# ScalarE applies the second layer norm, attention output from f16 parts, first expert layer of image 1 made during the gate's work

## The chip, the cores and the metric

One core of a Trainium2 chip runs one kernel. Its engines work in parallel, each through its own queue in order: PE (TensorE: matmuls and transposes), DVE (VectorE), ACT (ScalarE), POOL (GpSimd), SP (issues DMAs). They meet at semaphores. The metric is the device time of one execution in microseconds.

## The reference, cut to what matters

```python
x = x + conv_experts(gn(x))          # 32 images of 96 channels x 784 pixels; 4 experts: relu(w1 x + b1), w2, + b2
                                      # weighted by which experts the top-2 gate ever picks
t = tokens(x)                         # 784 tokens of 96 channels
def attn(x):                          # 12 heads of 8; x = layernorm(t), eps 1e-5
    q, k, v = heads(x @ qkv_w + qkv_b);  q = q * d ** -0.5
    fk, fv = f(k), f(v)               # f(t) = t + 1 if t >= 0 else exp(t)
    A = einsum('bhdn,bhne->bhde', fk, fv) * gauss
    attn = A - lambda_full * A        # lambda_full from exp(sum(lk1*lv1)) - exp(sum(lk2*lv2)) + const
    return (q @ attn) @ proj_w + proj_b
t = t + attn(layernorm(t))
t = t + ffn(layernorm(t))             # W1 (384) and W2 as signs by groups, gelu between,
x = from_tokens(t)                    # both outputs scaled by the largest value of a group of 6 images
```

## The kernel before

**Gate, 0 to about 77 us.** x comes in by DMA in pieces of four images; group norm statistics and the gate of all images are made as they arrive, and the weights are prepared between them. Before the images start, `step(0, 0)` on PE (L1150 on) makes the first expert layer of image 0 tile by tile (`hidden`, three f16 products of two halves each), with filler matmuls between (`keep_busy`) while the gate's last parts pass over DVE.

**One step per image.** `step(m, r)` exists once on each engine, with i = 2m + r. The step works on three images at once: the experts and first norm of image i (`experts`), the attention of image i - 1 (`attend`), the second norm and first FFN layer of image i - 2 (`ffn`). Steps 0 to 3 are unrolled, 4 to 31 run in hardware loops or unrolled in the same order, and `last_attend` follows; then the second FFN layer of 30 images runs to the end. The order on each engine is written out by hand. In a middle step:
- PE: `hidden` of tiles 0 and 1, transposes of t2T to tokens (slot 3), `hidden` tile 2, `mix` tile 0 (f32, against hT), transposes of tok1 to channels (slot 0), `mix` tiles 1 and 2, keys and values in two parts (`kv`, L1105), transposes of tok2 to channels (slot 2), of t1cm to tokens, sum of keys times values (L1243), two FFN tiles, A times wq (L1255), St times projw (L1261), the third FFN tile, and the output, R times xh1T (L1267), f32.
- DVE: statistics of the second norm (L1517, L1524), the low part xh_lo (L1587), application of the second norm (L1530), t1cm (L1616), two feature maps (L1576), low part of big (L1624), mask (L1513), statistics of the first norm (L1517, L1524), two maxima of FFN tiles (L1536), t2T (L1647), the third maximum, application of the first norm (L1530).
- ACT: relu of tiles 0 and 1 (L777), tok2 out of PSUM (L763), relu of tile 2, xh_hi (L767), xh1T, the same in f32 (L771), two exponentials (L784), big (L808), tok1 (L763), St (L818), R (L820), and the norm of image i + 2 (L753, L756).
- POOL: waits for the first norm's application of image i, then the low part of xn (L579), then for each norm the variance plus eps (L606) and the power -1/2 (L609), seven columns at once, one for each chunk of 112 tokens.

`ln_mv` holds mean and variance of a chunk, `ln_rs` the root. `tok1` and `tok2` are normalised in place. kv_unit are scales of keys and values, made on one partition (`kv_row`) in the gate and spread by PE. `projb` is added by t2T's instruction. Am, St, R are the 96-wide matrices of the attention: mask times sum, times wq, times projw.

## Time and profile before

| | us |
|---|---|
| median of 3 runs | 785.99 (785.55 to 786.26) |
| the profiled execution, time | 787.79 |
| the profiled execution, span | 786.1 |
| mean granted clock of TensorE | 0.977 of full |

Busy shares of the span: PE 94%, DVE 85%, ACT 63%, PE's weight loads 61%, POOL 26%. The span runs from the first to the last instruction; the time has what lies around it too. DMA is heavy only in the first 66 us, when x comes in, and after 600 us.

A row of the timeline names the start, the duration, the engine, the line and what is written from what; xN means that N instructions are taken together. Consecutive instructions of one engine can overlap a little, so the durations of N add up to more than the row. On PE, an f32 matmul shows as two passes.

### The profile page before, as it was taken

What the parts mean: (1) busy time and instruction counts of PE and PEld (TensorE: products, weight loads), DVE (VectorE), ACT (ScalarE), POOL (GpSimd) and SP (SyncE); (2) the same over time, 40 slices, a digit from 0 to 9 for tenths busy, and PEclk for the clock granted to TensorE, in tenths of its full rate; (3) what the DMA queues carried; (4) which work ended last, traced back from release to release, by engine and by line L of the source; (5) the groups of instructions that cost most, each with busy time, mean ns of one, the idle gap of its engine ahead of it and who ended that gap; (6) DMA issues with size and microseconds to landing.
All of it is one profiled execution on the core that took longest, in us unless ns stands there. A gap on an engine that the chain in (4) does not pass through costs nothing.

```text
span 786.1 us, 15365 instructions
## 1 busy us (share of the span) xinstructions
PE 736.7 (94%) x4811; PEld 482.4 (61%) x4811; DVE 671.6 (85%) x2001; ACT 498.5 (63%) x701; POOL 202.7 (26%) x240
## 2 busy tenths in 40 slices
PE   6699799999999999999999999999999999999991
PEld 3365456666677666677666676666776565555550
DVE  3577379999899999899998999998999678999997
ACT  1544356566666566666666565665664698988980
POOL 2352122232322233322323322323222001121110
PEclk9889999999999999999999999999999999999996
DMA  9880011111111111111111111111110102654445
GB/s 211 185 197 1 17 31 46 33 33 46 31 31 46 31 32 45 31 31 46 31 46 31 31 43 34 31 46 31 31 31 15 31 1 31 126 88 60 62 62 123
DMA packets 17773, 41.40 MB, mean 53 GB/s; under 512 B 4663, under 2 KB 4949, under 8 KB 17749
## 3 DMA queue, kind: packets, MB, share of 16 engines
q1 hardware_dynamic: 14552, 33.27, 16.4%
q0 software_dynamic: 2688, 7.23, 6.6%
q10 hardware_dynamic: 509, 0.60, 0.3%
q8 instruction: 13, 0.21, 0.1%
q14 instruction: 11, 0.09, 0.0%
HBM read 22.28 MB, written 18.67 MB: 52 GB/s over the span
## 4 chain that ended last, share of the span: by engine, by line
PE 63%; DVE 15%; ACT 8%; issue 6%; SPq 3%; DMA 2%; POOL 2%; DVEq 1%; ACTq 0%; POOLq 0%
PE slot L1056 15%; PE slot L1040 11%; PE slot L1267 6%; PE slot L1243 6%; PE slot L903 5%; PE slot L1062 5%; PE slot L1067 5%; DVE stage L1576 4%; PE slot L1105 4%; ACT stage L784 4%; SPq L463 3%; DVE stage L1563 1%; PE slot L1305 1%; PE slot L1301 1%; DMA big<-in_x 1%
## 5 line engine op out<-in xcount | busy, mean ns | idle before, releaser
L1056 PE MATMUL slot<-hT,w2s 128*96 128x392 f32 x384 | 138.2, 497 | 2.2 <-ACT hT L777 2.2
L1530 DVE TENSOR_SCALAR tok<-tok,ln_mv,ln_rs 112x96 f32<-112x96 f32 x434 | 109.2, 322 | 6.9 <-POOL ln_rs L609 4.4
L777 ACT ACTIVATE hT<-slot,b1c,w_unit 128x784 f32<-128x784 f32 x96 | 95.9, 1003 | 21.9 <-PE slot L1040 21.9
L609 POOL TENSOR_TENSOR ln_rs<-ln_ve,pow_half 112x7 f32<-112x7 f32 x62 | 91.8, 1481 | 4.8
L1056 PEld LDWEIGHTS slot<-hT,w2s 128*96 128x96 f32 x384 | 61.0, 165 | 49.3 <-issue 44.6
L1067 PE MATMUL slot<-big,W1b 96*128 (+1 forms) x360 | 89.2, 329 | 0.0
L839 ACT ACTIVATE hT<-slot,s 128x784 f32<-128x784 f32 x90 | 80.3, 913 | 8.1 <-DVE stage L1563 5.1
L1062 PE MATMUL slot<-big,W1b 99*128 (+1 forms) x360 | 84.4, 329 | 0.0
L1536 DVE TENSOR_REDUCE ymax<-slot 128x784 f32 (+1 forms) x90 | 83.4, 954 | 0.0
L579 POOL TENSOR_TENSOR xn_lo<-xn,xn_hi 96x784 f16<-96x784 f32 x32 | 54.4, 1699 | 109.8 <-DVE tok L1530 109.8
L606 POOL TENSOR_TENSOR ln_ve<-ln_mv,ln_eps 112x7 f32<-112x7 f32 x62 | 12.5, 202 | 269.4 <-DVE ln_mv L1524 265.9
L1517 DVE BATCH_NORM_STATS2 ln_st<-tok 112x6 f32<-112x96 f32 x434 | 75.0, 243 | 1.7 <-ACT tok L763 1.6
L784 ACT ACTIVATE stage<-slot,kv_bias,kv_unit 112x768 f32<-112x768 f32 (+1 forms) x62 | 53.3, 907 | 29.0 <-PE slot L1105 29.0
L1563 DVE SCALAR_TENSOR_TENSOR stage<-hT,stage 128x784 f16<-128x784 f32 x60 | 57.9, 971 | 12.2 <-ACT stage L848 11.4
L1576 DVE SCALAR_TENSOR_TENSOR stage<-stage,kv_unit,slot 112x768 f32<-112x768 f32 x64 | 55.7, 910 | 2.7 <-ACT stage L784 1.0
L636 POOL DMA_DIRECT2D out<-t2T x24 | 19.7, 824 | 142.5 <-DVE t2T L1703 141.4
L1587 DVE TENSOR_TENSOR xh_lo<-slot,xh_hi 96x784 f16<-96x784 f32 x32 | 31.0, 970 | 28.9 <-ACT xh_hi L767 28.9
L903 PE MATMUL slot<-con,tok 112*96 112x112 f32 x434 | 51.9, 259 | 1.0 <-DVE tok L1530 1.0
L903 PEld LDWEIGHTS slot<-con,tok 112*96 112x96 f32 x434 | 43.9, 125 | 13.1 <-issue 11.1
L1062 PEld LDWEIGHTS slot<-big,W1b 99*128 99x128 bf16 x360 | 34.7, 98 | 27.5 <-issue 11.5
L767 ACT CAST xh_hi<-slot 96x784 f16<-96x784 f32 x32 | 25.8, 807 | 40.4 <-PE slot L903 40.4
L1301 PE MATMUL slot<-stage,W2b 128*96 128x392 f16 x240 | 46.3, 332 | 3.5 <-DVE s2e L1689 1.2
...
## 6 DMA issues: line engine op xcount, KB each, us to landing
...
```

Of the source, the lines that this page charges most:

```text
L609: nc.gpsimd.tensor_tensor(ln_rs[n][:, :], ln_ve[n][:, :], pow_half[0:TOK, 0:CHUNKS], ALU.pow).then_inc(ln_rstd[n], 1)
L777: nc.scalar.activation(hT[:, t, :].rearrange("p (a n) -> p a n", a=2), halves(t, P), ACT.Relu, scale=w1_unit[:, t:t + 1], bias=b1c[:, t:t ...
L784: nc.scalar.activation(ekv[:, j0:j0 + n, :], chunks(k, n, 256, 2 * C), ACT.Exp, bias=kv_bias[:, :], scale=kv_unit[0:TOK, 0:1]).then_inc(e_ ...
L839: nc.scalar.activation(gel[:, t, :].rearrange("p (a n) -> p a n", a=2), halves(t if k is None else k, P), ACT.Gelu, scale=s1[:, bass.ds(g, ...
L903: return mm(o, i, ident[0:rows, 0:rows], start=start, stop=True, is_transpose=True, skip_group_check=True)
L1040: ins = mm(S[k][:, h, 0:HALF], w[:, rows], x_part[:, h * HALF:(h + 1) * HALF], start=n == 0, stop=n == 2, skip_group_check=True)
L1056: ins = mm(S[k][0:C, h, 0:HALF], w2s[:, v, t, :], hT[:, t, h * HALF:(h + 1) * HALF], start=t == 0, stop=t == TILES - 1, skip_group_check=True)
L1062: mm(S[k][:, h, 0:HALF], W1b[:, t * P:(t + 1) * P], big[:, f, 0, h * HALF:(h + 1) * HALF], start=True, stop=False, skip_group_check=True)
L1067: ins = mm(S[k][:, h, 0:HALF], W1b[0:C, t * P:(t + 1) * P], big[0:C, f, 1, h * HALF:(h + 1) * HALF], start=False, stop=True, skip_group_ch ...
L1530: ins = V.tensor_scalar(dst[:, j, :], src[:, j, :], ln_mv[n][:, j, 0:1], ln_rs[n][:, j:j + 1], ALU.subtract, ALU.mult)
L1536: V.tensor_reduce(ymax[:, bass.ds(3 * f + t, 1)], halves(k, P), AX.XY, ALU.max, apply_absolute_value=True).then_inc(ymax_done, 1)
L1576: V.scalar_tensor_tensor(fkv[:, j0:j0 + n, :], ekv[:, j0:j0 + n, :], kv_unit[0:TOK, 1:2], chunks(k, n, 256, 2 * C), ALU.min, ALU.max).then ...
```

## The change

- **Second norm on ACT.** DVE still makes the statistics of tok2, in two parts (chunks 0 to 3, then 4 to 6, with one more chunk's statistics between), each with its own semaphores. POOL makes for each part variance + eps, the negated mean, the root and the product of the two (`shift`), ahead of the low part of xn in its queue. ACT then applies them chunk by chunk, scale * x + shift, ahead of the exponentials (`apply2`). DVE's seven applications of the second norm go.
- **Attention output from f16 parts.** xh1T and its copy go. R is copied as f16 (R_hi, ACT), DVE makes the rest (R_lo) behind the first norm's statistics, and PE makes three f16 products of each half (`attention_out`). For the range of f16 all is scaled by a power of two, r; t2T's instruction multiplies by it in place of adding projb, which is now row 96 of projw. The scales are worked out on all partitions from the largest entries of the weights (`attention_units`, on DVE behind the gate's flags).
- **First expert layer of image 1 in the gate.** `hidden` of image 1 for tiles 0 and 2 takes the place of the filler, tile 1 follows the transposes of image 0's tokens; the values go to a tile of their own, h_second, of which t2T is now a part. Step 1 begins with the mix.

```diff
+        LN_PARTS = [(0, 0, CHUNKS), (1, 0, CH_A), (1, CH_A, CHUNKS)]
+        FIRST_HIDDEN = [(0, 0), (0, 2), (1, 0), (0, 1), (1, 2)]
...
-            def rstd(n, b):
-                pool.wait_ge(ln_mean[n], b + 1)
-                nc.gpsimd.tensor_tensor(ln_ve[n][:, :], ln_mv[n][:, :, 1], ln_eps[:, :],
-                                        ALU.add).then_inc(ln_var[n], 1)
-                pool.wait_ge(ln_var[n], b + 1)
-                nc.gpsimd.tensor_tensor(ln_rs[n][:, :], ln_ve[n][:, :], pow_half[0:TOK, 0:CHUNKS],
-                                        ALU.pow).then_inc(ln_rstd[n], 1)
+            def rstd(part, b):
+                n, j0, j1 = LN_PARTS[part]
+                pool.wait_ge(ln_mean[part], b + 1)
+                nc.gpsimd.tensor_tensor(ln_ve[n][:, j0:j1], ln_mv[n][:, j0:j1, 1], ln_eps[:, j0:j1],
+                                        ALU.add).then_inc(ln_var[part], 1)
+                if part > 0:
+                    nc.gpsimd.tensor_scalar(ln_negative[:, j0:j1], ln_mv[n][:, j0:j1, 0], -1.0, None, ALU.mult)
+                pool.wait_ge(ln_var[part], b + 1)
+                nc.gpsimd.tensor_tensor(ln_rs[n][:, j0:j1], ln_ve[n][:, j0:j1], pow_half[0:TOK, j0:j1],
+                                        ALU.pow).then_inc(ln_rstd[part], 1)
+
+            def shift(part, b):
+                n, j0, j1 = LN_PARTS[part]
+                pool.wait_ge(ln_rstd[part], b + 1)
+                nc.gpsimd.tensor_tensor(ln_nm[:, j0:j1], ln_negative[:, j0:j1], ln_rs[n][:, j0:j1],
+                                        ALU.mult).then_inc(ln_shift[part - 1], 1)
 
             def step(m, r, next_=True):
                 i = 2 * m + r
+                if not isinstance(i, int) or i >= 2:
+                    rstd(1, i - 2)
+                    shift(1, i - 2)
+                    rstd(2, i - 2)
+                    shift(2, i - 2)
                 if next_:
                     pool.wait_ge(xh1_ready, i)
                     xn_rest(1 - r, i + 1)
-                if not isinstance(i, int) or i >= 2:
-                    rstd(1, i - 2)
                 rstd(0, i)
...
-            def xh1_whole(i):
-                act.wait_ge(xh1_lo_ready, i)
-                nc.scalar.copy(*channels(xh1T[0:C, :], 0)).then_inc(xh1T_ready, 1)
+            def apply2(f):
+                for part in (1, 2):
+                    n, j0, j1 = LN_PARTS[part]
+                    act.wait_ge(ln_shift[part - 1], f + 1)
+                    for j in range(j0, j1):
+                        ins = nc.scalar.activation(tok2[:, j, :], tok2[:, j, :], ACT.Identity,
+                                                   scale=ln_rs[n][:, j:j + 1], bias=ln_nm[:, j:j + 1])
+                ins.then_inc(xh2_ready, 1)
...
-                    xh1_whole(i)
+                if ffn:
+                    apply2(i - 2)
+                if attend:
                     exp_kv(0, 3, 0, CH_A)
...
+            def attention_out(done):
+                def product(h, r_part, x_part, first=False, last=False):
+                    rows = C if x_part is xh1_lo else C + 1
+                    return mm(S[3][0:C, h, 0:HALF], r_part[0:rows, :], x_part[0:rows, h * HALF:(h + 1) * HALF],
+                              start=first, stop=last, skip_group_check=True)
+
+                pe.wait_ge(r_hi_ready, done)
+                product(1, R_hi, xh1_hi, first=True)
+                product(1, R_hi, xh1_lo)
+                pe.wait_ge(r_lo_ready, done)
+                product(1, R_lo, xh1_hi, last=True)
+                product(0, R_hi, xh1_hi, first=True)
+                product(0, R_hi, xh1_lo)
+                product(0, R_lo, xh1_hi, last=True).then_inc(ao_ready, 1)
...
-                    keep_busy(0, 0, 4)
+                    pe.wait_ge(xn_lo_ready, 2)
+                    hidden(0, 0, 1)
                     pe.wait_ge(seen_ready, GATES)
                     hidden(1, 1, r)
                     presences()
                     pe.wait_ge(h_ready, 2)
-                    keep_busy(0, 1, 8)
+                    hidden(2, 2, 1)
                     weights_flagged()
-                    pe.wait_ge(h_ready, 3)
+                    pe.wait_ge(h_ready, FIRST_HIDDEN.index((0, 1)) + 1)
+                elif second:
+                    pass
...
+                if second:
+                    pe.wait_ge(h_ready, len(FIRST_HIDDEN))
+                    pe.wait_ge(tok1_ready, 1)
+                    mix(1, 1, 0, h_second)
+                elif experts and not first:
                     pe.wait_ge(h_ready, 3 * i + 2)
                     mix(1, 1, 0)
...
+                if second:
+                    mix(1, 1, 2, h_second)
+                    pe.wait_ge(h_ready, len(FIRST_HIDDEN) + 1)
+                    mix(1, 1, 1, h_second, last=1).then_inc(y_mixed, 1)
...
+                if first:
+                    hidden(1, 0, 1)
...
+            def attention_units():
+                kv, q, proj, lam_max = (w_max_all[:, 0, n:n + 1] for n in range(W_KINDS))
+                kv_b, q_b, proj_b_max = (w_max_all[:, 1, n:n + 1] for n in range(W_KINDS - 1))
+                unit, inverse, squared, exponent = (kv_unit[:, n:n + 1] for n in range(4))
+                r, r_inverse, bound, both = (r_unit[:, n:n + 1] for n in range(4))
+                f, f2 = feature[:, 0:1], feature[:, 1:2]
+                dve.wait_ge(w_max_copied, 1)
+                V.tensor_tensor(unit, kv, kv_b, ALU.max)
+                link(V.scalar_tensor_tensor(f, kv, float(C), kv_b, ALU.mult, ALU.add))
+                V.tensor_scalar(unit.bitcast(I32), unit.bitcast(I32), F32_EXPONENT, None, ALU.bitwise_and)
+                link(V.tensor_scalar(f, f, 1.0, FEATURE_CAP, ALU.max, ALU.min))
+                V.tensor_scalar(unit, unit, KV_RANGE, 1.0 / KV_RANGE, ALU.max, ALU.mult)
+                V.tensor_tensor(f2, f, f, ALU.mult)
+                link(V.tensor_tensor(both, q, q_b, ALU.max))
+                V.tensor_scalar(kv_exp[:, :], unit.bitcast(I32), F32_MANTISSA_BITS, None, ALU.logical_shift_right)
+                V.tensor_tensor(squared, unit, unit, ALU.mult)
+                link(V.scalar_tensor_tensor(bound, f2, float(HW * C * HD) * float(HD) ** -0.5, both, ALU.mult, ALU.mult))
+                V.reciprocal(inverse, unit)
+                link(V.scalar_tensor_tensor(bound, bound, R_CAP, proj, ALU.min, ALU.mult))
+                V.tensor_copy(exponent, kv_exp[:, :]).then_inc(kv_unit_ready, 1)
+                link(V.scalar_tensor_tensor(bound, bound, R_CAP, lam_max, ALU.min, ALU.mult))
+                link(V.scalar_tensor_tensor(bound, bound, R_CAP, proj_b_max, ALU.min, ALU.add))
+                link(V.tensor_scalar(bound.bitcast(I32), bound.bitcast(I32), F32_EXPONENT, None, ALU.bitwise_and))
+                link(V.tensor_scalar(r, bound, R_RANGE, 1.0 / R_RANGE, ALU.max, ALU.mult))
+                link(V.reciprocal(r_inverse, r))
+                V.tensor_copy(St[C:C + 1, C:C + 1], r_inverse[C:C + 1, :])
+                link(V.tensor_tensor(both, squared, r_inverse, ALU.mult))
+                V.tensor_scalar(gauss[:, :], con[0:C, K_GAUSS:K_GAUSS + C], lam_e[:, 2:3], both[0:C, :],
+                                ALU.mult, ALU.mult).then_inc(fold_in, 1)
+
+            attention_units()
...
+            def r_low(i):
+                dve.wait_ge(r_hi_ready, i)
+                V.tensor_tensor(R_lo[:, :], S[3][0:C + 1, 0, 0:C], R_hi[:, :], ALU.subtract).then_inc(r_lo_ready, 1)
...
+            def stats2(f):
+                chunk_stats(tok2, range(CH_A)).then_inc(ln_stats[1], 1)
+                chunk_stats(tok2, range(CH_A, CH_A + 1))
+                moments(1, f + 1)
+                chunk_stats(tok2, range(CH_A + 1, CHUNKS)).then_inc(ln_stats[2], 1)
+                moments(2, f + 1)
...
-                    stats(1, tok2, 2 * i - 1)
+                    stats2(f)
...
-                if ffn:
-                    apply(1, tok2, tok2, f, xh2_ready)
...
-                    for t in range(SPLIT):
-                        split_tile(0, 0, t)
+                    split_tile(0, 0, 0)
+                    r_low(i)
...
-                    stats(0, tok1, 1 if isinstance(i, int) and i == 0 else 2 * i)
+                    stats1(i)
+                if attend and not scales:
+                    r_low(i)
...
-                                           projb[:, 0:1], t1cm[1 - r][:, :].rearrange("p (a n) -> p a n", a=2),
-                                           ALU.add, ALU.add).then_inc(t2_ready, 1)
+                                           r_unit[0:C, 0:1], t1cm[1 - r][:, :].rearrange("p (a n) -> p a n", a=2),
+                                           ALU.mult, ALU.add).then_inc(t2_ready, 1)
...
```

## Rows read from the trace of the kernel before

**Rows 1.** The page: busy time, share of the span and instructions, each engine.
```profile
PE 736.7 (94%) x4811; PEld 482.4 (61%) x4811; DVE 671.6 (85%) x2001; ACT 498.5 (63%) x701; POOL 202.7 (26%) x240
```

**Rows 2.** Timeline (start, duration, engine, line, what): key-value sums, steps 2, 4, 31.
```profile
119.49 1.47 PE L1243 MATMUL slot<-stage 112*96 112x96 f32 x14
...
153.80 1.47 PE L1243 MATMUL slot<-stage 112*96 112x96 f32 x14
...
604.15 1.48 PE L1243 MATMUL slot<-stage 112*96 112x96 f32 x14
```

**Rows 3.** Chain of waits (start, duration, what), one step: the excursion from PE.
```profile
367.50 1.01 PE slot L1105 x12
368.51 0.03 issue
368.54 1.00 ACT stage L784
369.54 0.03 issue
369.56 1.02 DVE stage L1576
370.58 0.04 issue
370.63 1.47 PE slot L1243 x14
```

**Rows 4.** Timeline of one step, DVE, ACT and PE.
```profile
359.45 1.03 DVE L1647 SCALAR_TENSOR_TENSOR t2T<-slot,projb,t1cm 96x784 f32<-96x784 f32 x1
...
362.99 1.22 DVE L1517 BATCH_NORM_STATS2 ln_st<-tok 112x6 f32<-112x96 f32 x7
...
364.35 0.58 DVE L1524 BATCH_NORM_AGGREGATE ln_mv<-ln_st 112x2 f32<-112x6 f32 x7
...
373.67 0.58 DVE L1524 BATCH_NORM_AGGREGATE ln_mv<-ln_st 112x2 f32<-112x6 f32 x7 [0.15 <-DVE ln_st L1517]
...
374.14 0.24 ACT L820 COPY R<-slot 97x96 f32<-97x96 f32 x1 [0.60 <-PE slot L1261]
374.16 1.82 DVE L1536 TENSOR_REDUCE ymax<-slot 128x784 f32 x2
...
374.43 1.56 PE L1267 MATMUL slot<-xh1T,R 97*96 97x392 f32 x4
```

**Rows 5.** Chain of waits: six f16 matmuls of 392 columns.
```profile
378.56 0.99 PE slot L1040 x6
```

**Rows 6.** Groups by form, POOL (count, busy us, mean ns): roots of 7 and 4 columns.
```profile
L609 POOL TENSOR_TENSOR ln_rs<-ln_ve,pow_half 112x7 f32<-112x7 f32 x62 | 91.8, 1481 | 4.8
...
L606 POOL TENSOR_TENSOR ln_ve<-ln_mv,ln_eps 112x7 f32<-112x7 f32 x62 | 12.5, 202 | 269.4 <-DVE ln_mv L1524 265.9
...
L543 POOL TENSOR_TENSOR gn_scale<-gn_var,pow_half 96x4 f32<-96x4 f32 x8 | 8.1, 1015 | 39.7 <-ACT gn_var L673 39.6
```

**Rows 7.** Groups by form, ACT; then the timeline of its three operations of 96 columns.
```profile
L753 ACT ACTIVATE xn<-xs,gn_shift,gn_scale 96x784 f32<-96x784 f32 x28 | 29.1, 1040 | 4.3 <-issue 2.8
...
L756 ACT CAST xn_hi<-xn 96x784 f16<-96x784 f32 x30 | 25.4, 845 | 3.4
...
L710 ACT ACTIVATE w_raw<-w_raw,w_inv 128x96 f32<-128x96 f32 x3 | 0.9, 359 | 0.0
...
37.10 0.89 ACT L710 ACTIVATE w_raw<-w_raw,w_inv 128x96 f32<-128x96 f32 x3
```

**Rows 8.** Timeline of step 3, DVE: two maxima, then t2T.
```profile
139.94 1.82 DVE L1536 TENSOR_REDUCE ymax<-slot 128x1 f32<-128x784 f32 x2
141.82 1.03 DVE L1647 SCALAR_TENSOR_TENSOR t2T<-slot,projb,t1cm 96x784 f32<-96x784 f32 x1
```

**Rows 9.** Timeline of the gate's end and steps 0 and 1.
```profile
75.05 0.17 DVE L1485 TENSOR_SCALAR flags<-slot 128x8 f32<-128x8 f32 x1
75.25 0.16 DVE L1486 TENSOR_TENSOR flags<-flags 128x4 f32<-128x4 f32 x1
...
78.85 0.62 DVE L1396 TENSOR_TENSOR stage<-slot,stage 112x448 f32<-112x448 f32 x1
...
80.97 1.03 DVE L1616 SCALAR_TENSOR_TENSOR t1cm<-slot,bias,xs 96x784 f32<-96x784 f32 x1 [1.50 <-PE slot L1056]
...
87.82 1.77 DVE L1530 TENSOR_SCALAR tok<-tok,ln_mv,ln_rs 112x96 f32<-112x96 f32 x7 [1.92 <-POOL ln_rs L609]
...
94.33 0.84 PE L903 MATMUL slot<-con,tok 112*96 112x112 f32 x7
```

199 lines of the change are left out of this document (106 added, 93 removed).

## Prediction, made before the changed kernel was run

> **What bounds the kernel now.** I read four views in turn. The page first: PE is busy 94% of the span and DVE 85% [rows 1], so both are near full and an average settles nothing. Nearly all of the kernel's first 600 us are equal steps, one per image, so second comes the period of one step, from the starts of the same PE group: from 153.80 to 604.15 us there are 27 steps, 450.35 us, 16.68 us each; the two before took 34.31 us together, because a late part of the gate sits in them [rows 2]. Third the chain of waits inside one step: it runs on PE for the whole step but for one excursion of 2.09 us, in which the exponential (ACT) and the first feature map (DVE) lie before the PE group that sums keys and values [rows 3]. So PE sets the period. Fourth the timeline of one step for the other engines, which tells how far behind each comes if PE gets quicker [rows 4]. I name X the start of the step's first exponential (368.54); everything is counted from it.
>
> **Part 1, attention output from f16 parts.** It removes two f32 matmuls per image: four PE passes, 374.43 to the end of the last, 1.56 us [rows 4]; a pass costs 0.327 us between starts (1.31 for four, as the next group starts after them). It adds six f16 matmuls of the same 392 columns. An f16 matmul of that width takes a sixth of the 0.99 us that the chain gives for six, 0.165 us [rows 5]: 0.98 us. PE gets 0.33 us shorter per step; if PE stayed the bound, the period would be 16.35. ACT loses one copy of 0.81 us that nobody else in the loop waits for. DVE gains one subtraction, R_lo, of the size of the mask product (0.25 us), placed after the seven aggregations of the first norm. They end at 373.67 + 0.58 = 374.25, which is X + 5.71. But R_lo needs R_hi, whose ACT copy starts at 374.14 and takes 0.24: X + 5.84 [rows 4]. So R_lo starts at X + 5.88 and ends at X + 6.13, and the two maxima behind it, which now start at X + 5.62 (374.16), start at X + 6.05: 0.43 us later, of which 0.17 is waiting. PE itself doesn't stand: two products with R_hi (0.33) cover the subtraction.
>
> **Part 2, second norm on ACT.** DVE loses seven operations (1.77 us), ACT gains seven of 112 x 96 with scale and bias both read from a column, and POOL has to make the roots, the negated means and the shifts in two parts first. None of it is a matter of load, since neither engine is near full; it is one of order. ACT's queue now reads: xh_hi copy, four applications, three applications, and only then the two exponentials. In the kernel before nothing stands between the end of the keys' matmuls and the exponential. So the roots come onto the way to X. I sum that way from t2T's instruction on DVE, at 359.45:
> - t2T to the first statistic of the second norm: 362.99 - 359.45 = 3.54 us (a maximum and the first norm's seven applications lie between; both stay).
> - Statistics of four chunks: three steps of 0.163 and 0.243 for the last, 0.73 us; then the wait of 0.14 that stands ahead of the aggregations now (1.22 us from 362.99 ends at 364.21, they start at 364.35); four aggregations 0.37 [rows 4]. 1.24 us.
> - POOL: hand-over 0.08, add 0.20, and a negation of the same size, together some 0.35 where the two overlap a little (an estimate; 0.40 without); the root starts at 0.43. A root of 7 columns takes 1.48 and one of 4 takes 1.015 [rows 6], 0.155 a column, so 1.02 for four and 0.86 for three. Root until 1.45, hand-over 0.08, product 0.20: 1.73. Second part: add, negation until about 2.06, root until 2.92, hand-over, product: 3.20. ACT starts the last three at 3.24. It started the first four at 1.77.
> - ACT: no row has this operation. Below: three ACT operations of 128 x 96 with a scale column took 0.89 together, 0.27 between starts with 0.36 for one. A second column costs as much again: 1.04 against 0.845 us for 784 columns from SBUF is 0.195 for two [rows 7]. That gives 0.455 for one and, with the same overlap of 0.09, 0.36 between starts. Above: 0.46, without overlap. I take 0.36, as the rows with one column overlap too. Four take 1.44 (to 3.21, in time), three take 1.08: the exponential starts at 4.32.
>
> Of this operation, the Trainium skill (ScalarE: Activation LUTs, What ACT_TABLE_LOAD costs) says that each column operand adds about 93 ns and neighbours overlap by as much; with its formula a 96-column operation with two takes 359 ns between starts. No row shows it for this form; the sum would be the same by it.
>
> Sum: X' = t2T + 3.54 + 1.24 + 4.32 = t2T + 9.10. And t2T: from X the two maxima start at 6.05, take 1.82 and t2T follows 0.06 later, as it does where DVE is the later one (139.94 + 1.82 = 141.76, then 141.82) [rows 8]: X + 7.93. **The period of this round through DVE, POOL and ACT is 17.03 us**, against 16.35 for the round of PE. The longer one holds: +0.35 us for each of 27 steps, +9.5 us. PE then waits about 0.7 us in each step, after it had waited only 0.3. The second norm's transposes don't come into it: they need the last application at X' + 0.1 and PE is there about then.
>
> The two steps before: 2 x 17.03 and 1.0 for the gate's late reciprocals, which now lie on DVE's round: 35.06 against 34.31, +0.75. Getting to the first of them +0.1 (roots in parts after 111.99 instead of whole). Behind the loop R_lo stands ahead of the last norm (0.4) and once more behind a split, with PE waiting (0.2): +0.6. The last copy's removal gives part of it back; I leave that in the range.
>
> **Part 3, first expert layer of image 1 early.** PE has filler matmuls in the gate (4 and 8); three blocks of six matmuls of 0.165 take their place at 1.0 us each, one of them after the transposes of image 0. The filler cost as much, so image 0 isn't later through PE. What goes is the stretch in which image 1's layer was multiplied and mixed behind image 0's tokens: transposes to channels could start when the first norm is applied, at 87.82 + 1.77 = 89.59, but start at 94.33, 4.74 us later [rows 9]. With the hidden values ready, eight passes of the mix run before that and four after the last relu: cover enough. But DVE gets a new line of 21 small operations ahead of image 0's t1cm: all the ranges are worked out there. Eleven wait for the one before, 0.20 from start to start (75.05 to 75.25); nine don't, about 0.1 each (an estimate, between nothing and 0.20), and one product of 96 x 96 takes 0.3: 3.4 us. DVE was free at 78.85 + 0.62 = 79.47 and t1cm waited for PE until 80.97, so 1.5 of it are covered and 1.9 push t1cm. The gain is 4.74 - 1.9 = 2.8. In step 1 there is no waiting for the whole copy of xh1 (0.2) and the output is shorter (0.3). **-3.3 us.** The new waits of PE on ranges and weights stand ahead of step 1's keys, when POOL is done with them for over 10 us.
>
> **Sum.** 9.5 + 0.75 + 0.1 + 0.6 - 3.3 = +7.65. The profiled execution has a span of 786.1 and a time of 787.8, 1.8 above the median of 786.0; differences carry over: **793.6 us**.
>
> **Rivals.**
> 1. *PE's round holds after all* (faster). The round of 17.03 has many hand-overs and two priced operations that no row shows. If the ACT operations are as cheap as those with one column (0.27), the last three save 0.27; a root of three at 0.7 saves 0.16; R_lo without the wait 0.17: 16.43, and PE's 16.35 to 16.45 sets the period. 29 x -0.33 = -9.6, with the front -12.9, behind it 0: 773; with half of it won, 778.5. For it: PE's own work really shrinks and DVE's load falls by 1.5. Against it: each term is at its lower end.
> 2. *ACT's operations don't overlap* (slower still). At 0.46 the first four end at 3.61, the last three at 4.99: period 17.70, 29 x 1.02 = 29.6, in all about 814. Half way, 803. Against: every row of short ACT operations overlaps.
> 3. *The change doesn't do at the front what it says.* The 21 operations take 0.2 each, all waiting, and what they push is answered late on PE too, because the mix of image 1 waits for image 0's tokens. The front gives nothing: 797.
> 4. *Both rounds are near 16.75*: 29 x 0.07 = 2, less 3.3 for the front, plus 0.6: 785.5, no change.
>
> **How the numbers follow.** Forecast 0.55 (787 to 800), rival 1 0.20, rival 2 0.08, rival 3 0.09, rival 4 0.08. The range has to leave out about 0.2: half of rival 1 below and most of rival 2 above: 778 to 804. A measurement of this kernel tells 0.2%, 1.6 us, from nothing. Faster than 784.4: rival 1 and a quarter of rival 4, rounded with the forecast's low tail to 0.24. Within: 0.11. Slower: 0.65.
>
> **What the profile after would show.** The starts of the PE group that sums keys and values 17.0 apart. ACT's three last applications back to back with the exponential, 0.36 apart, and the ones before them idle for POOL. PE waiting for DVE's feature map about a microsecond per step. R_lo right behind R_hi's copy. If the exponential starts right behind PE's keys and PE has no wait over 0.4 us, rival 1 holds. If the transposes of image 1 start later than 92 us, the front is wrong.

## The result, and the profile after it

The changed kernel takes **795.17 us** (median of four runs, 794.53 to 799.47) against 785.93 before (785.55 to 786.26): a ratio of 1.0119, 95% interval 1.0088 to 1.0151. It is slower by 9.2 us; forecast was 793.6, slower by 7.65. The profiled execution of the changed kernel has a span of 792.9 us and a time of 794.53.

The page of the changed kernel: busy time by engine, then the chain that ended last, by engine and by line.

```profile
span 792.9 us, 15663 instructions
PE 731.0 (92%) x4863; PEld 480.9 (61%) x4863; DVE 631.6 (80%) x1843; ACT 549.8 (69%) x879; POOL 240.3 (30%) x421
...
DVE 31%; PE 23%; ACT 16%; issue 15%; POOL 7%; DMA 3%; SPq 3%; DVEq 1%; ACTq 0%; POOLq 0%
ACT tok L802 8%; DVE tok L1638 7%; PE slot L1306 6%; DVE ymax L1644 5%; PE slot L1099 5%; DVE stage L1684 4%; POOL ln_rs L628 4%; ACT stage L818 4%; PE slot L1104 4%; DVE h_second L1754 3%; DVE ln_st L1613 3%; SPq L478 3%; DMA out<-h_second 2%; DVE ln_mv L1620 2%; PE slot L1364 1%
```

PE and DVE both do less than before [rows 1]; ACT and POOL do more, but are busy only 69% and 30% of the span; and the kernel is slower. So no engine's load sets the time. The chain says what does: it ran on PE for the whole of a step but for one excursion [rows 3], and now it passes DVE, POOL and ACT, with the new operation L802 (the second norm's application on ACT) at its head.

Next the period: the starts of the PE group that sums keys and values, L1306 here and L1243 in [rows 2]. Timeline, columns are start, busy time, engine, line, operation, in brackets the idle time before it and its releaser.

```profile
114.14 2.41 PE L1306 MATMUL slot<-stage 112*96 112x96 f32 x14 [0.47 <-DVE stage L1684]
132.65 1.47 PE L1306 MATMUL slot<-stage 112*96 112x96 f32 x14 [0.46 <-DVE stage L1684]
150.55 1.47 PE L1306 MATMUL slot<-stage 112*96 112x96 f32 x14 [0.47 <-DVE stage L1684]
...
609.93 1.47 PE L1306 MATMUL slot<-stage 112*96 112x96 f32 x14 [0.44 <-DVE stage L1684]
```

The 27 steps take 609.93 - 150.55 = 459.38 us, 17.01 each against 16.68; the two before them take 36.41 against 34.31. In each, PE has stood some 0.45 us for the feature map (DVE stage), where [rows 2] show no idle time. (The steps alternate between 17.06 and 16.95 us.) With the gate's flags as a mark (75.05 before [rows 9], 72.16 after) the two spans divide like this:

| stretch | before | after | predicted difference | measured |
|---|---|---|---|---|
| start to the gate's flags | 75.05 | 72.16 | 0 | -2.89 |
| flags to the group of step 2 | 44.44 | 41.98 | -3.2 | -2.46 |
| step 2 to step 4 | 34.31 | 36.41 | +0.75 | +2.10 |
| step 4 to step 31 | 450.35 | 459.38 | +9.5 | +9.03 |
| from there to the end of the span | 181.95 | 182.97 | +0.6 | +1.02 |
| all | 786.1 | 792.9 | +7.65 | +6.80 |

I don't count the first line as the change's doing. The traced execution of the kernel before took 1.8 us more than its median, that of the changed kernel 0.6 less, and together this is 2.4 of the 2.9 us. With image 1's layer in the gate the flags fall between 71.9 and 76.4 us in the executions below; in the three traces with filler in its place they fall at 75.05, 76.04 and 76.18, and that the filler has a part in this is not excluded. Without the first line the trace gives 9.7 us, near the 9.2 of the medians. The last line scatters too: in the traces of experiments 3 and 7, with the same code there, it is 182.54 and 182.53 us.

One step of the changed kernel, timeline of DVE, POOL and ACT, from one first exponential to the next (lines in between left out):

```profile
352.81 1.69 ACT L818 ACTIVATE stage<-slot,kv_bias,kv_unit 112x768 f32<-112x768 f32 x2
...
358.67 0.26 DVE L1609 TENSOR_TENSOR R_lo<-slot,R_hi 97x96 f16<-97x96 f32 x1 [0.17 <-ACT R_hi L857]
358.98 1.86 DVE L1644 TENSOR_REDUCE ymax<-slot 128x784 f32 x2
360.75 1.02 DVE L1754 SCALAR_TENSOR_TENSOR h_second<-slot,r_unit,t1cm 96x784 f32<-96x784 f32 x1
...
364.25 0.89 DVE L1613 BATCH_NORM_STATS2 ln_st<-tok 112x6 f32<-112x96 f32 x5
365.12 0.38 DVE L1620 BATCH_NORM_AGGREGATE ln_mv<-ln_st 112x2 f32<-112x6 f32 x4
...
365.95 1.03 POOL L628 TENSOR_TENSOR ln_rs<-ln_ve,pow_half 112x4 f32<-112x4 f32 x1
367.06 0.20 POOL L634 TENSOR_TENSOR ln_nm<-ln_negative,ln_rs 112x4 f32<-112x4 f32 x1
...
367.59 0.89 POOL L628 TENSOR_TENSOR ln_rs<-ln_ve,pow_half 112x3 f32<-112x3 f32 x1
368.55 0.19 POOL L634 TENSOR_TENSOR ln_nm<-ln_negative,ln_rs 112x3 f32<-112x3 f32 x1
...
367.29 2.67 ACT L802 ACTIVATE tok<-tok,ln_nm,ln_rs 112x96 f32<-112x96 f32 x7 [0.57 <-POOL ln_nm L634]
369.87 1.69 ACT L818 ACTIVATE stage<-slot,kv_bias,kv_unit 112x768 f32<-112x768 f32 x2
...
370.88 1.74 DVE L1684 SCALAR_TENSOR_TENSOR stage<-stage,kv_unit,slot 112x768 f32<-112x768 f32 x2 [1.30 <-ACT stage L818]
```

Read it as a loop: statistics on DVE (364.25), the first root on POOL (365.95), seven applications on ACT from 367.29 to the exponential at 369.87 without a gap, the feature map that has stood 1.30 us for that, and six microseconds later R_lo, the maxima and t2T, from which the next statistics follow. (The tensor that the profile calls h_second at L1754 is t2T; the two share their memory.)

### The profile page after: what moved, and what is told of

Same layout as the page of the kernel before. It is cut to its first block, busy times and chain, and to the rows that moved or that the text cites. A ratio compares the mean times of both kernels' runs of the same rounds, so it can differ in the third digit from the quotient of the medians.

```text
span 792.9 us, 15663 instructions
## 1 busy us (share of the span) xinstructions
PE 731.0 (92%) x4863; PEld 480.9 (61%) x4863; DVE 631.6 (80%) x1843; ACT 549.8 (69%) x879; POOL 240.3 (30%) x421
## 4 chain that ended last, share of the span: by engine, by line
DVE 31%; PE 23%; ACT 16%; issue 15%; POOL 7%; DMA 3%; SPq 3%; DVEq 1%; ACTq 0%; POOLq 0%
ACT tok L802 8%; DVE tok L1638 7%; PE slot L1306 6%; DVE ymax L1644 5%; PE slot L1099 5%; DVE stage L1684 4%; POOL ln_rs L628 4%; ACT stage L818 4%; PE slot L1104 4%; DVE h_second L1754 3%; DVE ln_st L1613 3%; SPq L478 3%; DMA out<-h_second 2%; DVE ln_mv L1620 2%; PE slot L1364 1%
## 5 line engine op out<-in xcount | busy, mean ns | idle before, releaser
L1093 PE MATMUL slot<-hT,w2s 128*96 128x392 f32 x372 | 132.6, 492 | 0.8 <-DVE w2s L1557 0.8
L623 POOL TENSOR_TENSOR ln_ve<-ln_mv,ln_eps 112x7 f32<-112x7 f32 (+2 forms) x92 | 18.4, 200 | 334.6 <-DVE ln_mv L1620 334.6
L628 POOL TENSOR_TENSOR ln_rs<-ln_ve,pow_half 112x7 f32<-112x7 f32 (+2 forms) x92 | 105.1, 1143 | 2.5
L811 ACT ACTIVATE hT<-slot,b1c,w_unit 128x784 f32<-128x784 f32 x93 | 93.2, 1005 | 17.8 <-PE slot L1077 15.2
L802 ACT ACTIVATE tok<-tok,ln_nm,ln_rs 112x96 f32<-112x96 f32 x210 | 80.0, 456 | 20.4 <-POOL ln_nm L634 20.4
L1093 PEld LDWEIGHTS slot<-hT,w2s 128*96 128x96 f32 x372 | 58.6, 163 | 44.9 <-issue 42.8
L664 POOL DMA_DIRECT2D out<-h_second x24 | 19.8, 825 | 143.0 <-DVE h_second L1810 142.0
L1306 PE MATMUL slot<-stage 112*96 112x96 f32 x434 | 46.6, 260 | 13.4 <-DVE stage L1684 13.3
L1638 DVE TENSOR_SCALAR tok<-tok,ln_mv,ln_rs 112x96 f32<-112x96 f32 x224 | 56.2, 320 | 1.9 <-POOL ln_rs L628 1.9
L1306 PEld LDWEIGHTS slot<-stage 112*96 112x96 f32 x434 | 41.4, 167 | 19.6 <-DVE stage L1684 19.6
## 6 DMA issues: line engine op xcount, KB each, us to landing
big<-out SPq DMA_DIRECT2D x1, 1764.0 KB, 10.5
```

Of the source, the lines that this page charges most:

```text
L628: nc.gpsimd.tensor_tensor(ln_rs[n][:, j0:j1], ln_ve[n][:, j0:j1], pow_half[0:TOK, j0:j1], ALU.pow).then_inc(ln_rstd[part], 1)
L802: ins = nc.scalar.activation(tok2[:, j, :], tok2[:, j, :], ACT.Identity, scale=ln_rs[n][:, j:j + 1], bias=ln_nm[:, j:j + 1])
L811: nc.scalar.activation(dst[:, t, :].rearrange("p (a n) -> p a n", a=2), halves(t if k is None else k, P), ACT.Relu, scale=w1_unit[:, t:t + 1],
L1093: ins = mm(S[k][0:C, h, 0:HALF], w2s[:, v, t, :], src[:, t, h * HALF:(h + 1) * HALF], start=t == 0, stop=t == last, skip_group_check=True)
L1306: ins = mm(S[3][0:C, 0, 0:C], fkv[:, j, 0:C], fkv[:, j, C:2 * C], start=j == 0, stop=j == CHUNKS - 1)
L1638: ins = V.tensor_scalar(src[:, j, :], src[:, j, :], ln_mv[n][:, j, 0:1], ln_rs[n][:, j:j + 1], ALU.subtract, ALU.mult)
```

## The experiments

All ratios are to the kernel before, run beside each kernel on the same chip. Periods are means over the 27 steps from step 4 to step 31 of the profiled execution, taken from the same PE group.

**Experiments 1 and 2: the two halves of the loop's change apart.** The first undoes part 2 in the changed kernel (the norm goes back to DVE, the roots to one piece), the second puts part 2 alone into the kernel before.

```
-        LN_PARTS = [(0, 0, CHUNKS), (1, 0, CH_A), (1, CH_A, CHUNKS)]
+        LN_PARTS = [(0, 0, CHUNKS), (1, 0, CHUNKS)]
...
-                if ffn:
-                    apply2(i - 2)            # ACT
...
+                if ffn:
+                    apply(1, tok2, f).then_inc(xh2_ready, 1)   # DVE
```

> The changed kernel with its second norm back on DVE (whole, as before); the f16 output and the early layer of image 1 stay. Theory A (DVE and PE were almost level before, and R_lo pushes DVE's round whoever applies the norm): R_lo still delays the maxima by 0.43 us, so the period is about 17.0 us instead of 16.68, and with the front's gain of some 5 us the time is about 790. Rival B (PE set the period alone, the norm on ACT is the only harm): the period falls to 16.35 to 16.45 and the time to 770 to 776.

Measured: 787.91 us (784.04 to 789.03), ratio 1.0016 [0.9999, 1.0033], period 16.76. Of the 9.2 us, 7.3 are gone: the norm on ACT is what costs. It also shows that the f16 output with R_lo on DVE is worth nothing in this loop. PE was shortened and the period went up from 16.68 to 16.76. Rival B (PE set the period alone) is out; theory A is right in kind, and its 17.0 was 0.24 too long. The page's chain has moved from PE (63% before) to DVE:

```profile
DVE 43%; PE 23%; issue 15%; POOL 8%; ACT 5%; SPq 3%; DMA 2%; DVEq 2%; ACTq 0%; POOLq 0%
```

> The kernel before with only the second norm moved to ACT and POOL; the f32 output with its copy xh1T stays, and so does the late layer of image 1. Theory A: ACT's applications now stand behind the copy xh1T, which waits for DVE's xh_lo; the copy ends at X + 15.6, seven applications of 0.37 follow, the exponential starts at X + 18.1: period 18.1 us, time 785.9 + 29 x 1.45 = 828. Rival (the round is POOL's roots, the copy fits beside them): period 16.7 to 17.0, 786 to 796.

Measured: 835.1 us (830.8 to 836.5), ratio 1.0608 [1.0569, 1.0646]. The timeline of ACT in it:

```profile
353.59 0.81 ACT L787 COPY xh1T<-slot 96x784 f32<-96x784 f32 x1 [1.04 <-DVE xh_lo L1627]
354.30 2.61 ACT L794 ACTIVATE tok<-tok,ln_nm,ln_rs 112x96 f32<-112x96 f32 x7
...
371.70 0.81 ACT L787 COPY xh1T<-slot 96x784 f32<-96x784 f32 x1 [1.04 <-DVE xh_lo L1627]
```

Copy to copy it is 18.11 us, as theory A had it. (The mean period is 18.22, for two of the 27 steps took 19.7; in both the granted clock is 0.79 over some 8 us.) The full copy of xh1 waits for DVE's xh_lo and stands ahead of the seven applications, so these start at 354.30 where the first shift was ready at 352.93 (POOL, 352.73 + 0.20). The f16 parts of part 1 are therefore not a second gain beside part 2 but its condition: without them ACT's queue has one more step in the same place, and the loss is 49 us and not 9. (Some 2 of the 49 are part 3, which this kernel lacks as well.)

**Experiment 3: the front's part undone.** The first expert layer of image 1 goes back behind the gate.

```
-        FIRST_HIDDEN = [(0, 0), (0, 2), (1, 0), (0, 1), (1, 2)]
+        FIRST_HIDDEN = [(0, 0), (0, 2), (0, 1)]
...
-                    pe.wait_ge(xn_lo_ready, 2)
-                    hidden(0, 0, 1)
+                    keep_busy(0, 0, 4)
```

> The changed kernel with only the early layer of image 1 undone (filler matmuls back, layer behind image 0's tokens). Prediction's front: 3.3 us slower than the changed kernel, 798.5. Rival: the 2.9 us by which the gate's flags came earlier in the changed kernel's profile are the whole gain of the front and come from elsewhere; then the time is 795 to 796.

Measured: 797.33 us (795.82 to 800.19), ratio 1.0134 [1.0108, 1.0160], 2.2 us over the changed kernel by the medians; the ranges and the intervals of the two overlap, so the times alone don't settle it. The traces do, when counted from the gate's flags: to the group of step 4 it is 156.68 - 76.18 = 80.50 us in this kernel and 150.55 - 72.16 = 78.39 after the change, 2.1 less. So the front gives two thirds of the 3.3 us forecast; experiment 11 looks for the rest.

**Experiment 4: a cheaper application on ACT.** The kernel leaves out the shift by the mean, so its result is not the layer norm; it only tells what the second column costs.

```
-                        ins = nc.scalar.activation(tok2[:, j, :], tok2[:, j, :], ACT.Identity,
-                                                   scale=ln_rs[n][:, j:j + 1], bias=ln_nm[:, j:j + 1])
+                        ins = nc.scalar.activation(tok2[:, j, :], tok2[:, j, :], ACT.Copy,
+                                                   scale=ln_rs[n][:, j:j + 1])
```

> The changed kernel with ACT's seven applications reading a scale column only; the shift by the mean is left out. Each should take 0.36 instead of 0.46 us and start 0.27 instead of 0.37 after the one before. Theory A (the last three lie on the round): exponential 0.27 us earlier, period 16.8, time 795.2 - 7.8 = 787.4. Rival (the round hangs on DVE and PE, the applications are covered): no change, 795.

Measured: 785.54 us (782.64 to 789.17), ratio 0.9993 [0.9974, 1.0013]. ACT's timeline:

```profile
363.18 1.17 ACT L802 ACTIVATE tok<-tok,ln_rs 112x96 f32<-112x96 f32 x4 [0.57 <-POOL ln_nm L634]
364.67 0.91 ACT L802 ACTIVATE tok<-tok,ln_rs 112x96 f32<-112x96 f32 x3 [0.32 <-POOL ln_nm L634]
365.48 1.69 ACT L818 ACTIVATE stage<-slot,kv_bias,kv_unit 112x768 f32<-112x768 f32 x2
```

With one column the operations start 0.27 us apart and ACT is done with the first four 0.32 us before POOL's second shift; with two it was 0.37 apart and never idle. The period falls from 17.01 to 16.74, theory A. The last three applications are on the path, 0.09 us each is 0.27 in the period: a term of the sum, confirmed at its size. Over the kernel that is 9.6 us, as much as the whole slowdown.

**Experiment 5: only the first four chunks on ACT.** The second root then no longer lies ahead of the exponential; DVE applies chunks 4 to 6.

```
-                for part in (1, 2):
+                for part in (1,):                                  # ACT's apply2
...
+                if ffn:
+                    apply(2, tok2, f).then_inc(xh2_rest, 1)        # DVE, behind xh_lo
```

> Edit: as the changed kernel, but ScalarE applies the second norm only to chunks 0 to 3 (the part whose roots come first); VectorE applies it to chunks 4 to 6 itself, one operation behind the low part of the hidden layer, and GpSimd makes no negation and no shift for that part. Theory A (the period of 17.06 us is the chain from VectorE's statistics over GpSimd's second roots to ScalarE's seven applications and the exponential behind them): the exponential no longer waits for the second part, which costs the root, the shift and three applications (about 1.1 us of 0.37 each, with the wait of 1.3 us that VectorE's fkv has for it); the round is then VectorE's own or TensorE's, near 16.4 to 16.5 us, and 29 rounds x 0.6 us less give 777 to 779 us. Rival B (the second root only moves from ScalarE's queue to VectorE's: VectorE now stands for GpSimd's roots, as it did before the change): rounds near 16.7 to 16.75, 785 to 787 us, no better than the kernel before. Rival C (TensorE is what sets 17.06): no change, 795 us.

Measured: **807.06 us** (803.7 to 807.9), ratio 1.0253 [1.0229, 1.0277]. All three theories were wrong: two forecast a gain and one no change, and it is 12 us slower than the changed kernel by the medians (10.5 by the ratios), period 17.40. Two lines of its timeline:

```profile
373.73 2.15 DVE L1639 TENSOR_SCALAR tok<-tok,ln_mv,ln_rs 112x96 f32<-112x96 f32 x3 [0.64 <-POOL ln_rs L629]
373.66 1.67 POOL L596 TENSOR_TENSOR xn_lo<-xn,xn_hi 96x784 f16<-96x784 f32 x1
```

Three operations that should take 0.8 us take 2.15. The view of that line over ten of its instructions:

```profile
L1639 DVE TENSOR_SCALAR tok<-tok,ln_mv,ln_rs x10: 317/320/1667, 367.9 to 375.6; 112x96 f32<-112x96 f32 x10
```

Shortest, median and longest in ns: the longest takes 1667. It is the one that starts 0.07 us after POOL's xn_lo, which takes 1.67 us, and it ends 0.07 us behind it. In the kernel before, the longest of 434 such operations was 333 ns. The release of the root starts both: DVE waits for it, and POOL's next instruction is xn_lo. Experiment 8 takes only this meeting away.

**Experiment 6: R_lo behind the first maximum** instead of ahead of both.

```
-                if attend and not scales:
-                    r_low(i)
                 if ffn:
-                    for t in range(SPLIT):
-                        absmax(f, t, t)
+                    absmax(f, 0, 0)
+                if attend and not scales:
+                    r_low(i)
+                if ffn:
+                    absmax(f, 1, 1)
```

> Edit: as the changed kernel, with the low part of the relu (0.26 us, and a wait of 0.17 us for ScalarE's high part in front of it) made by VectorE behind the first of its two maxima instead of ahead of them. Theory A (the maxima begin the chain that sets the round, and what stands ahead of them is paid in every round): the second maximum ends no earlier in sum but the wait of 0.17 us is covered: 17.06 becomes about 16.89, 29 x 0.17 = 5 us, 790 us. Rival B (the maxima wait for TensorE's scores and not for the low part): no change, 795 us. Rival C (the low part's consumer, the second expert layer's matmuls on TensorE, is delayed by 0.9 us and TensorE then stands for it): slower, 797 to 800 us.

Measured: 792.06 us (790.01 to 796.26) beside 786.68 for the kernel before, ratio 1.0060 [1.0039, 1.0080]: 0.6% less than the changed kernel, some 4.7 us. DVE's timeline:

```profile
360.56 0.25 DVE L1609 TENSOR_TENSOR R_lo<-slot,R_hi 97x96 f16<-97x96 f32 x1
360.73 0.96 DVE L1644 TENSOR_REDUCE ymax<-slot 128x784 f32 x1
361.87 1.03 DVE L1755 SCALAR_TENSOR_TENSOR h_second<-slot,r_unit,t1cm 96x784 f32<-96x784 f32 x1 [0.18 <-PE slot L1153]
```

The wait of 0.17 for R_hi is gone and t2T has a new one of 0.18 for PE's products, which now wait for R_lo; the mean period is 16.95. So theory A holds in kind, what stands ahead of the maxima is paid in every round, but only 0.06 of its 0.17 us a step stays, 1.7 us of the kernel. The traced execution is the slowest of the four, with its flags at 76.39; counted from the flags it is 718.2 us to the end of the span against 720.7 for the changed kernel. Another 1.2 us lie ahead of step 2 (40.74 us behind the flags against 41.98), where TensorE's clock was low for a shorter time (experiment 11), which is not R_lo's doing. So not all of the 4.7 us is this edit's.

**Experiment 7: the dropped load back.** The change also drops a load of the projection's bias as a column, 96 packets of 4 bytes, and the flags came 2.9 us earlier in the trace after.

```
+            act.dma_start(projb[:, :], proj_b.rearrange("(c a) -> c a", a=1)).then_inc(projb_loaded, 16)
```

> Edit: as the changed kernel, with the load that the change drops (96 packets of 4 bytes for the column of the projection's bias, in ScalarE's queue) issued again and waited for. In the trace after the change the gate's flags are there at 72.16 us, before it at 75.05 us. Theory A (the 96 tiny packets hold up the image's transfers behind them, and dropping them gave these 2.9 us): the gate comes back to 75 us, and the kernel takes 795.2 + 2.9 = 798 us. Rival B (the difference is the scatter of the transfers from one execution to another): the gate stays where an execution puts it and the time is 795 us, within 1 us.

Measured: 793.76 us (793.01 to 796.49), ratio 1.0096 [1.0072, 1.0121], and the flags in its trace:

```profile
72.23 0.17 DVE L1547 TENSOR_SCALAR flags<-slot 128x8 f32<-128x8 f32 x1 [0.19 <-PE slot L1121]
```

Rival B. The flags are at 72.2 with the load too, and at 76.18 and 76.39 in experiments 3 and 6 without it. It is the scatter of one execution, and nothing of the front may be read from absolute times; hence the counting from the flags.

**Experiment 8: experiment 5, with xn_lo kept off DVE's applications.**

```
                 if next_:
                     pool.wait_ge(xh1_ready, i)
+                    if not isinstance(i, int) or i >= 2:
+                        pool.wait_ge(xh2_rest, i - 1)
                     xn_rest(1 - r, i + 1)
```

> Edit: as e5_split_4_3, with one wait more: GpSimd's low part of the next image's normalised input (xn_lo, 1.67 us) waits until VectorE has applied the second norm to chunks 4 to 6. In the trace of e5 the first of VectorE's three applications takes 1.67 us where the others take 0.32, it starts at 373.73 and GpSimd's xn_lo runs from 373.66 for 1.67 us; in the kernel before and after the change xn_lo never runs beside such an application (the longest of 434 took 0.333 us). Theory A (a VectorE tensor_scalar that starts while GpSimd's xn_lo runs stands until that has ended, and this alone is why e5 was slower than the changed kernel): the three applications take 0.8 us again, the round of VectorE's chain goes from 17.43 to about 16.1, TensorE's own of some 16.35 is then the longer, 29 rounds x 1.0 us less than e5: 777 to 779 us, faster than both kernels. Rival B (the wait for the second root on VectorE is what costs): the applications take 0.8 us and the chain moves the wait elsewhere, rounds near 16.75, 786 us. Rival C (xn_lo, now 0.8 us later, is needed by TensorE's next first layer): rounds near 17, 793 us.

Measured: **781.45 us** (780.92 to 782.84), ratio 0.9951 [0.9937, 0.9964], period 16.63: one wait more, 25.6 us less by the medians (the two ran on different chips; by the ratios it is 24), and faster than the kernel before. In the timeline the applications take 0.81 again, and xn_lo follows them:

```profile
361.32 0.81 DVE L1641 TENSOR_SCALAR tok<-tok,ln_mv,ln_rs 112x96 f32<-112x96 f32 x3 [0.64 <-POOL ln_rs L629]
...
362.35 1.68 POOL L596 TENSOR_TENSOR xn_lo<-xn,xn_hi 96x784 f16<-96x784 f32 x1 [1.07 <-DVE tok L1641]
```

Theory A is right on the cause; nothing but the wait differs from experiment 5. Its size was not met: 777 to 779 needed PE's round at 16.35, and it is 16.63. PE is the bound again (63% of the chain), so why is its round not shorter by the 0.33 us that part 1 saves? PE stands in front of the first and the third group of the first layer. The weight load of the first group:

```profile
352.97 0.11 PEld L1079 LDWEIGHTS slot<-xn_hi,w_hi 96*128 96x128 f16 x2 [0.38 <-DVE ymax L1647]
```

PE's products end at 352.63 + 0.17 = 352.80 and the next group starts at 352.97, when DVE's first maximum has ended; the third group starts 0.70 us behind the transposes ahead of it (354.97 to 355.67) where it was 0.58 before (361.14 to 361.72). R_lo, DVE's price for PE's saving, stands ahead of those maxima and gives about 0.29 us back to PE.

**Experiment 10: R_lo off DVE.** ACT copies R once more in f32, POOL subtracts, PE makes its two products with R_lo last.

```
+                    nc.scalar.copy(R[:, :], S[3][0:C + 1, 0, 0:C]).then_inc(r_whole_ready, 1)      # ACT
...
+                    pool.wait_ge(r_whole_ready, i)
+                    nc.gpsimd.tensor_tensor(R_lo[:, :], R[:, :], R_hi[:, :],
+                                            ALU.subtract).then_inc(r_lo_ready, 1)
                 rstd(0, i)
```

> Edit: as e8_low_part_later, and the low part of R no longer on VectorE: ScalarE copies R once more, whole and f32 (0.24 us, behind the high part), and GpSimd subtracts from it, ahead of the roots of the first norm; TensorE makes its four products with the high part first and the two with the low part last. In the trace of e8 TensorE's round is 16.63 us and its own work about 16.35: its first matmuls of the first layer wait for VectorE's first maximum (352.80 would be possible, 352.97 it is), its third group for the third maximum (355.55 and 355.67), and VectorE's maxima are late because R_lo and its wait (0.43 us) stand ahead of them. Theory A (the f16 parts save TensorE 0.33 us a round, but R_lo's place on VectorE takes 0.28 of it back through the maxima): the maxima start 0.25 to 0.4 us earlier against TensorE, the round becomes 16.35 to 16.4, 29 x 0.25 = 7 us less than e8: 774 us. Rival B (GpSimd's R_lo comes later than TensorE needs it, 0.66 us behind its first product; the wait then stands in the round in place of the other): 16.6, 781 us. Rival C (the additional copy on ScalarE pushes the hidden layer's relus or the norm's roots come later): 16.8, 785 us.

Measured: **775.88 us** (774.8 to 777.67), ratio 0.9868 [0.9847, 0.9889], period (590.49 - 146.50) / 27 = 16.44; once more, beside experiment 11, 775.07 us (773.76 to 776.87), ratio 0.9850 [0.9827, 0.9873].

> Edit: none against e10_rlo_gpsimd; the same kernel once more, beside e11 on the same chip, so that a difference of 1.6 us can be told. Every theory: 775.9 us, within 1 us; the start of image 1's transposes 18.1 to 18.5 us behind the gate's flags wherever the flags themselves fall (72 to 76 us in the executions so far).

```profile
363.82 1.82 DVE L1658 TENSOR_REDUCE ymax<-slot 128x784 f32 x2
...
364.26 0.37 POOL L653 TENSOR_TENSOR R_lo<-R,R_hi 97x96 f16<-97x96 f32 x1 [4.67 <-ACT R L866]
```

The maxima start 0.49 us behind the start of the seven aggregations (363.33), without a wait between, and R_lo is made beside them. Theory A was right on the cause, and nearly on the size (774 forecast). Now most of what part 1 was costed at is there: PE's round is 0.24 us below the 16.68 before, of the 0.33 forecast. The steps alternate between 16.33 and 16.56 us, so every other one has the whole saving; in the others PE's first layer starts 0.23 us behind the last product (365.13 to 365.36) for no wait that the trace names, and the cause stays open.

**Experiment 11: fillers in PE's wait at the front.** On top of experiment 10:

```
+                if first:
+                    keep_busy(3, 0, 11)
                 if experts:
                     pe.wait_ge(t1_ready, i + 1)
                     to_tokens(1, t1cm[r], tok1_in_psum)
```

> Edit: as e10_rlo_gpsimd, and eleven filler matmuls of 0.21 us behind the mix of image 0, where TensorE sits idle for 2.66 us until VectorE has made t1cm. In the traces with the hidden layer of image 1 made early (after the change, e10) the granted clock is 1.00 until 80 us and 0.50 from 82 to 86: one relu group takes 1.96 us instead of 0.99, the mix of 12 passes 5.8 instead of 4.2, and image 1's transposes to channels start 18.1 to 18.4 us behind the gate's flags, where the prediction had 16.2. Theory A (the pushed t1cm makes TensorE idle long enough for the clock to fall, and this is what the front's gain was lost to): the clock stays at 1.00 over the front, the transposes start 1.5 to 1.7 us earlier against the flags, 774.3 us. Rival B (they wait for the norm's application, or the clock falls all the same): no change beyond 0.3 us, 775.9 us. Rival C (the fillers delay the transposes of t1cm): 0.3 us slower, 776.2 us.

Measured: **773.37 us** (772.54 to 777.51), ratio 0.9841 [0.9813, 0.9869], 1.7 us under the repeat of experiment 10 beside it by the medians. The intervals of the two ratios overlap, and one of the five runs took 777.51, so the times make the gain likely and no more; the traces show where it comes from. Busy time by stretches, first of the changed kernel, then of this one; the columns are the stretch and its length, then busy us and instructions of PE, PEld, DVE, ACT and POOL, the granted clock, the share of the DMA engines and GB/s.

```profile
80.00:82.00 2.00, 1.21 (x8) 1.20 (x9) 0.74 (x1) 0.00 (x0) 0.00 (x0) 0.55 0.17 28
82.00:84.00 2.00, 2.00 (x8) 1.08 (x7) 1.05 (x7) 0.72 (x1) 0.00 (x0) 0.50 0.34 122
84.00:86.00 2.00, 2.00 (x5) 0.89 (x4) 0.74 (x9) 1.84 (x4) 0.94 (x2) 0.50 0.00 0
```

```profile
80.00:82.00 2.00, 1.62 (x13) 1.00 (x12) 1.06 (x2) 0.06 (x1) 0.00 (x0) 1.00 0.00 0
82.00:84.00 2.00, 2.00 (x10) 1.03 (x9) 1.22 (x7) 1.72 (x3) 0.00 (x0) 1.00 0.58 151
84.00:86.00 2.00, 2.00 (x8) 0.98 (x7) 0.58 (x7) 1.88 (x4) 1.19 (x2) 1.00 0.00 0
```

And the mix of image 1 with the transposes of its tokens to channels, which end the front; the changed kernel first:

```profile
80.79 1.37 PE L939 MATMUL slot<-con,t1cm 96*112 96x96 f32 x7 [2.74 <-DVE t1cm L1722]
...
83.91 5.66 PE L1093 MATMUL slot<-h_second,w2s 128*96 128x392 f32 x12
...
90.28 0.84 PE L939 MATMUL slot<-con,tok 112*96 112x112 f32 x7
```

```profile
82.81 4.16 PE L1102 MATMUL slot<-h_second,w2s 128*96 128x392 f32 x12
...
88.40 0.88 PE L948 MATMUL slot<-con,tok 112*96 112x112 f32 x7 [0.57 <-DVE tok L1654]
```

The granted clock was 0.50 (1.2 of 2.4 GHz) behind PE's idle 2.74 us and stays at 1.00 when the idle time is filled; 0.55 is the mean of a stretch that holds both. From the gate's flags (72.47 here) to the transposes it is 15.93 us, against 18.12 after the change and 18.36 in the repeat of experiment 10, so the trace gives 2.4 us for the fillers; and the transposes now wait for DVE's application, as the prediction had assumed all along. The Trainium skill (TensorE: Matmul & The Clock Gate, Part 1: The HAM clock gate) says that the array's clock is either half or full, by how busy it has been; both traces agree, with 0.50 and 1.00.

Two more readings belong to this. First, how long the clock stays low is not fixed by the code. Read in stretches of 0.25 us, it was low in the front for about 7 us in the changed kernel and in experiments 1, 4, 7, 8 and 10 (and 10's repeat), but for about 3.5 us in experiments 5 and 6, which have the same code there and nearly the same wait; their transposes start 16.75 and 16.88 us behind the flags. Experiment 6:

```profile
85.03 0.79 PE L939 MATMUL slot<-con,t1cm 96*112 96x96 f32 x7 [2.65 <-DVE t1cm L1722]
...
93.27 0.84 PE L939 MATMUL slot<-con,tok 112*96 112x112 f32 x7
```

Second, the kernel before was not at the full clock in its front either. The mix of image 1 there, behind a wait of 2.17 us, took 5.64 us in place of 4.16, with about 3.5 us at half clock, and the 4.74 us that part 3 set out to remove [rows 9] were measured on that:

```profile
88.00 5.64 PE L1056 MATMUL slot<-hT,w2s 128*96 128x392 f32 x12 [2.17 <-ACT hT L777]
```

## Why the prediction was right, point by point

**The period: right, for the reason given.** Counted from X, the first exponential at 352.81, the prediction's steps against the trace:

| step | predicted | measured |
|---|---|---|
| R_lo starts | X + 5.88 | 5.86 |
| maxima start | X + 6.05 | 6.17 |
| t2T starts | X + 7.93 | 7.94 |
| to the first statistic | + 3.54 | + 3.50 |
| to the end of four aggregations | + 1.24 | + 1.25 |
| to the first shift | + 1.73 | + 1.76 |
| to the second shift | + 3.20 | + 3.24 |
| to the exponential | + 4.32 | + 4.37 |
| period | 17.03 | 17.06 in this step, 17.01 in the mean |

One pair of errors cancels in it: the maxima start 0.12 us later than forecast, and from there to t2T it is 1.77 us where 1.88 was taken.

The two operations that no row showed came out at the value taken: ACT's application with two columns takes 0.46 and starts (2.67 - 0.46) / 6 = 0.37 after the one before it (0.36 taken, ends 0.27 and 0.46); the root of three columns takes 0.89 (0.86 taken). That rules out rival 2. Experiment 4 moved one term of the chain by its size and experiment 6 another by part of it, and the time moved with both; experiments 5 and 8 took the last two terms out altogether, and in 8 the period fell to 16.63. By the figure of the Trainium skill (ScalarE: Activation LUTs, What ACT_TABLE_LOAD costs) that the prediction quotes, an estimate of 0.359 us between starts follows; the trace says 0.37.

**Rival 1, PE's round of 16.35 as what holds: its number was wrong.** The step that failed is in part 1: "if PE stayed the bound, the period would be 16.35". With the chain out of the way PE's round is 16.63 (experiment 8). The prediction itself had the maxima 0.43 us later through R_lo, and carried that into DVE's round only, though PE's first layer waits for the same maxima. A first sign of it was in the trace after the change: PE stood 0.45 us a step for the feature map, where the prediction took about 0.7 and, among its signs, about a microsecond. It did no harm to the forecast, since the chain was the longer. But rival 1's 773 us was out of reach however cheap the chain: at 16.63 its own sum gives 786.0 - 29 x 0.05 - 3.3 = 781 us, and experiment 8, which comes nearest to that case, measured 781.45. Rival 4's period of 16.75 is what experiments 1 (16.76) and 4 (16.74) measured, though in both the chain runs through DVE, not PE.

**The two periods before the loop: +2.10, not +0.75.** The step that failed is "2 x 17.03 and 1.0 for the gate's late reciprocals". The 1.0 stands for what the two steps have over the period. Before, it was 0.24 and 0.71 us (16.92 and 17.39); after, it is 1.50 and 0.89 (18.51 and 17.90), so nearly all of the error is in the first of the two. The trace of that step has a term that the sum lacked, PE's clock again: PE waited 1.54 us for ACT's applications, and the granted clock behind that was low (a row of PE, then two stretches with the granted clock behind POOL's column).

```profile
112.21 0.88 PE L939 MATMUL slot<-con,tok 112*96 112x112 f32 x7 [1.54 <-ACT tok L802]
...
112.00:116.00 4.00, 3.32 (x26) 3.13 (x27) 2.62 (x3) 3.07 (x5) 0.57 (x1) 0.79 0.12 45
116.00:120.00 4.00, 4.00 (x23) 2.49 (x22) 2.44 (x17) 1.00 (x3) 1.16 (x2) 0.78 0.01 2
```

The group at 114.14 takes 2.41 us there against 1.47 in the other steps. What goes with it is PE's wait ahead of these transposes, whoever it is for: in the eight traces where it is 1.31 us or more the clock falls there (in experiment 1 it is 1.49 us and for DVE, ACT applies nothing, the group takes 2.56 and the two periods 35.69), and in the five where it is 0.91 or less, the kernel before among them, it doesn't (experiments 8 and 10: 33.6 and 32.9 us). No run filled this wait, so that the clock is all of the missing 1.35 us is not shown.

**The front: -2.1 to -2.5, not -3.3.** DVE's new line of small operations pushed t1cm as forecast (7.55 us behind the flags against 5.92, 1.6 where 1.9 was taken). The step that failed is the next one, "with the hidden values ready, eight passes of the mix run before that and four after the last relu: cover enough". It took PE to be in time because its work was shorter, and priced that work at the full clock. PE stood 2.74 us for the pushed t1cm (1.12 before), came out of it at half clock, and began the transposes 18.12 us behind the flags, where the prediction's own terms give 89.59 + 1.9 - 75.05 = 16.4, so 1.7 us late. In experiment 11 they begin at 15.93 and nothing is late. Some of the 1.7 us is the execution's: with the shorter low stretch of experiments 5 and 6 they begin at 16.75 and 16.88. Rival 3, no gain at the front, is out by the traces of experiment 3.

**The end: right within its scatter.** It is +1.02 in this trace where +0.6 was forecast; in the traces of experiments 3 and 7, with the same code there, it is +0.59 and +0.58. R_lo stands ahead of the last norm and once more with PE waiting, as said; the second wait was 0.50 us where 0.2 was taken.

**What the sum owes to luck.** The errors of the parts (+1.35, +0.7 and +0.4, less 0.5 in the loop) all but one went the same way, 2 us in all against the medians' 9.2; the total came within 1.6 us because nearly all of it was the period. The clock, a term that the sum lacked, and the scatter of one execution are both in these errors, so their small total is luck in part.
